# Attention softmaxes divided behind the weighted sums, both groups' scores in four banks, and the sink as a 37th key

## The chip, the cores and the metric

The kernel runs as one program on the 8 NeuronCores of one Trainium2 chip. Each core computes 4 of the 32 images and never talks to the others. The metric is the device time in microseconds of the slowest core. Each core has TensorE (PE, matrix products into the accumulation memory PSUM), VectorE (DVE), ScalarE (ACT), GpSimd (POOL) and SyncE (SP), each with its own instruction stream. They are ordered against each other by semaphores alone.

## The reference, cut to what matters

The reference is a small vision transformer with two layers on 96 x 96 images cut into patches of 16 x 16: 36 tokens of 192 features per image, 12 heads of 16. Layer 0 has attention with relative position tables and a routed mixture of small experts; layer 1 has causal attention with a learned sink and a quantised feed-forward layer. The change touches the two attentions:

```python
# layer 0 (the position tables are folded into q.k and into the values)
attn = softmax(q @ k.T * scale + q @ emb_k.T * scale)
out = attn @ v + attn @ emb_v
# layer 1
att = where(causal, q @ k.T * scale, -inf)
att = softmax(concatenate([sinks, att], axis=-1))[..., 1:]   # the sink takes a share, has no value
y = ((att @ v) @ W_proj + b_proj) * rezero
```

A softmax row is `exp(s - max) / sum(exp(s - max))`. Dividing by the sum can be done on the probabilities, or on `exp @ v` afterwards, since the sum belongs to the query alone.

## The kernel before

A core holds 144 tokens, as two groups `p` of two images (72 tokens, `GROUPS`, `GT`). The order of the work is written out by hand, one list per engine, and the lists are the blocks `tensor`, `scalar`, `vector`, `gpsimd` and `sync`. A wait in such a list holds everything behind it on that engine. Where PE would have nothing to do the list has `stay_warm(n, bank)`: n products of zeros, 512 columns each (L596), whose result nobody reads. PSUM has 8 banks of 512 fp32 columns.

The stages are: patch embedding (L694); layer norm; q, k and v of layer 0 (L720, L730, L752); attention 0; output projection (L778); layer norm; routing (L795 to L835); the experts as 128 units in sextets, each with a first product (L856), a gelu on ACT (L1081), spread weights (L882), a multiply on DVE (L1281) and a second product (L900); then q and k of layer 1 (L955, L959), attention 1, projection (L778) and the quantised feed-forward (L1309 to L1393).

The class `Attention` (L185 to L350) is used for both layers:

- `scores` (L213): per group, 24 small products of 36 x 36 into four banks, columns 0 to 107. Group 0 uses banks 0 to 3, group 1 banks 4 to 7. In layer 1 each bank first gets the causal mask by one product of 108 columns (L216).
- `shift` (L263): DVE takes each row's maximum (L267) and subtracts it, writing the differences to SBUF (L274). In layer 1 the sink enters by a small maximum (L271) and a small subtraction (L277).
- `scalar_exp` (L280): ACT's exponential over the group (L284), and over the sink's part (L287).
- `normalise` (L290): DVE sums the rows (L293), adds the sink's part (L298), inverts (L301) and multiplies every probability by its row's inverse (L305).
- `turn` (L227): PE transposes the probabilities in six pieces of 128 x 128 (L233). It waits for `normalise`. `copy_turned` (L308) moves the result to SBUF, 512 and 256 columns.
- `weighted_sums` (L241): 24 small products with the values (L249). `copy_sums` (L314) moves them to `UT`.

`vector` (L320) and `scalar` (L333) give each engine's order inside the attention: DVE does all of `shift` and `normalise` of group 0, then of group 1. In layer 0 the sums then go through `by_classes` (L738, 13 products of fp32 data, which the trace shows as 26 records) with one matrix for each position class; its result is copied to `OT0` by ACT (L1046) and DVE (L1177) and projected. In layer 1 the sums are projected at once, group by group.

Three other places matter. ACT's exponential needs its own function table. In layer 0 no line asks for it, and the load that is put in shows under L284; in layer 1 `preload(ACT.Exp, 3)` (L637) asks for it. The values are copied to SBUF by ACT in `copy_values` (L1033), after the first exponential. And during the experts ACT measures the weights of the later feed-forward in six pieces (L1093), one behind each second gelu from number `W_FROM` = 6 on; their totals are formed at sextet `W_AT` = 10 (L873) and the rounding on POOL (L1464 to L1469) starts from them. While attention 0 runs, POOL cuts the expert weights into three bf16 parts (L1416 to L1431).

## Time and profile before

| what | value |
|---|---|
| median of 3 runs | 128.69 us (127.39 to 129.42) |
| the profiled execution's own time | 127.22 us |
| its span (first to last instruction, slowest core) | 125.3 us |
| all cores' spans | 124.1 to 125.3 us |
| busy: PE, DVE, ACT, POOL | 110.3, 74.6, 59.9, 41.9 us |
| chain that ended last | PE 51%, DVE 20%, ACT 13%, DMA 9%, issue 3% |

The times in the views are microseconds from the first instruction of the span, on core 3 unless another is named. The profiled time is 1.92 us above its span; that rest lies around the program. PE's busy time includes the 142 products of zeros (37.1 us), so its share says little; the chain of waits is the view to start from.

### The profile page before, as it was taken

What the parts mean: (1) busy time and instruction counts of PE and PEld (TensorE: products, weight loads), DVE (VectorE), ACT (ScalarE), POOL (GpSimd) and SP (SyncE); (2) the same over time, 40 slices, a digit from 0 to 9 for tenths busy, and PEclk for the clock granted to TensorE, in tenths of its full rate; (3) what the DMA queues carried; (4) which work ended last, traced back from release to release, by engine and by line L of the source; (5) the groups of instructions that cost most, each with busy time, mean ns of one, the idle gap of its engine ahead of it and who ended that gap; (6) DMA issues with size and microseconds to landing.
All of it is one profiled execution on the core that took longest, in us unless ns stands there. A gap on an engine that the chain in (4) does not pass through costs nothing.

```text
span 125.3 us, 3268 instructions; the slowest of 8 cores (124.1 to 125.3 us)
## 1 busy us (share of the span) xinstructions
PE 110.3 (88%) x1369; PEld 67.5 (54%) x1369; DVE 74.6 (60%) x198; ACT 59.9 (48%) x134; POOL 41.9 (33%) x50
## 2 busy tenths in 40 slices
PE   3979899956999999989999999996799988999961
PEld 1447379723675454656566666543396656545430
DVE  5000801696316489993697777883713776794991
ACT  3100130624234666999687666605406351767720
POOL 3000049999900024289000089993300000002100
PEclk9999999999999999999999999999999999999999
DMA  3999983986789999910000000000000000000001
GB/s 106 201 235 245 412 309 101 268 189 149 209 201 290 312 308 304 337 60 5 0 0 0 5 0 5 0 0 5 0 0 3 5 0 5 0 0 0 3 5 35
DMA packets 4007, 13.51 MB, mean 108 GB/s; under 512 B 1096, under 2 KB 1752, under 8 KB 3480
## 3 DMA queue, kind: packets, MB, share of 16 engines
q1 hardware_dynamic: 3592, 12.19, 33.7%
q10 hardware_dynamic: 400, 1.11, 3.4%
q8 instruction: 11, 0.18, 0.6%
q14 instruction: 4, 0.03, 0.1%
HBM read 9.94 MB, written 0.11 MB: 80 GB/s over the span
## 4 chain that ended last, share of the span: by engine, by line
PE 51%; DVE 20%; ACT 13%; DMA 9%; issue 3%; POOL 1%; SPq 1%; DVEq 0%; POOLq 0%
DMA pack_first_f<-in_pack_first_f_dram 9%; PE banks L900 8%; PE banks L882 7%; PE banks L596 5%; PE banks L856 5%; PE banks L778 3%; ACT hidden L1081 3%; PE banks L720 3%; DVE a_probs L305 3%; PE banks L955 3%; PE banks L233 2%; PE banks L738 2%; ACT L637 2%; DVE a_row_sum L293 2%; ACT a_probs L284 2%
## 5 line engine op out<-in xcount | busy, mean ns | idle before, releaser
L596 PE MATMUL banks<-zeros 128*128 128x512 bf16 x142 | 37.1, 393 | 2.6 <-DVE zeros L1153 2.1
L1281 DVE TENSOR_TENSOR hidden<-hidden,banks 128x864 f32<-128x864 f32 (+1 forms) x22 | 22.0, 1024 | 4.4 <-PE banks L882 4.2
L1081 ACT ACTIVATE hidden<-banks 128x432 f32<-128x432 f32 (+1 forms) x43 | 20.3, 518 | 6.7 <-PE banks L856 6.6
L596 PEld LDWEIGHTS banks<-zeros 128*128 128x128 bf16 x142 | 12.9, 100 | 17.0 <-issue 2.2
L637 ACT ACT_TABLE_LOAD x9 | 11.5, 1283 | 2.3 <-issue 2.2
L856 PE MATMUL banks<-z_parts_by_row,w_parts_by_row 99*128 99x144 bf16 x128 | 12.1, 226 | 0.4 <-ACT hidden L1081 0.3
L900 PE MATMUL banks<-hidden,pack_w_f 128*16 128x144 f32 x256 | 12.0, 290 | 0.0
L882 PE MATMUL banks<-weight_parts_by_row,pack_experts_b 96*128 96x432 bf16 (+2 forms) x53 | 11.5, 314 | 0.6 <-ACT weight_parts_by_row L632 0.3
L856 PEld LDWEIGHTS banks<-z_parts_by_row,w_parts_by_row 99*128 99x128 bf16 x128 | 9.2, 97 | 3.4 <-ACT hidden L1081 1.4
L1473 POOL TENSOR_TENSOR y_gained<-y,pack_ffn_f 72x512 f32<-72x512 f32 x1 | 1.3, 1267 | 26.1 <-DVE y L1368 26.1
L148 ACT ACTIVATE ln_rstd<-ln_mean_var,pack_first_f 72x1 f32<-72x1 f32 x6 | 1.8, 295 | 13.0 <-DVE ln_mean_var L114 13.0
L1416 POOL CAST w_part<-pack_w_f 128x544 bf16<-128x544 f32 x4 | 2.4, 639 | 15.7 <-DMA pack_w_f<-in_pack_w_f_dram 15.7
L1464 POOL TENSOR_SCALAR pack_ffn_f<-pack_ffn_f,w_inverse 96x2048 f32<-96x2048 f32 (+1 forms) x2 | 2.9, 1439 | 12.8 <-DVE w_units L1279 12.8
L900 PEld LDWEIGHTS banks<-hidden,pack_w_f 128*16 128x16 f32 x256 | 5.2, 95 | 3.6 <-issue 0.7
L882 PEld LDWEIGHTS banks<-weight_parts_by_row,pack_experts_b 96*128 96x128 bf16 x53 | 3.6, 99 | 5.7 <-issue 3.6
L311 ACT COPY a_probs_by_key<-banks 128x512 f32<-128x512 f32 (+1 forms) x6 | 2.9, 516 | 7.5 <-PE banks L233 7.5
L1159 DVE TENSOR_TENSOR h<-banks,pack_first_f 72x192 f32<-72x192 f32 x2 | 0.7, 338 | 9.4 <-DMA pack_first_f<-in_pack_first_f_dram 9.4
L233 PE MATMUL banks<-pack_first_f,a_probs 128*128 128x128 f32 x24 | 3.5, 282 | 3.0 <-DVE a_probs L305 3.0
L694 PE MATMUL banks<-x_and_tok_w 128*72 128x192 f32 x24 | 5.3, 362 | 0.8 <-DMA x_and_tok_w<-in_emb_dram 0.8
L1469 POOL TENSOR_SCALAR w_in_rounded<-pack_ffn_f 96x2048 bf16<-96x2048 f32 x1 | 5.4, 5365 | 0.1
L1440 POOL TENSOR_TENSOR expert_exp<-expert_scores,best 128x320 f32<-128x320 f32 x2 | 1.5, 746 | 11.4 <-ACT expert_scores L1056 11.4
L694 PEld LDWEIGHTS banks<-x_and_tok_w 128*72 128x72 f32 x24 | 3.8, 160 | 2.8 <-DMA x_and_tok_w<-in_emb_dram 1.6
(188 smaller groups left out, 187.3 us busy)
## 6 DMA issues: line engine op xcount, KB each, us to landing
w_parts_by_row<-w_part SPq DMA_DIRECT2D x6, 512.0 KB, 5.3
pack_ffn_f<-in_pack_ffn_f_dram SPq DMA_DIRECT2D x1, 1760.0 KB, 14.7
pack_attention_f<-in_pack_attention_f_dram SPq DMA_DIRECT2D x1, 1452.5 KB, 16.7
pack_w_f<-in_pack_w_f_dram SPq DMA_DIRECT2D x1, 1088.0 KB, 14.2
pack_w_f<-in_pack_w_f_dram SPq DMA_DIRECT2D x1, 1024.0 KB, 8.5
pack_sums_f<-in_pack_sums_f_dram SPq DMA_DIRECT2D x1, 800.0 KB, 14.1
pack_qkv_f<-in_pack_qkv_f_dram ACTq DMA_DIRECT2D x1, 576.0 KB, 11.3
pack_experts_f<-in_pack_experts_f_dram SPq DMA_DIRECT2D x1, 512.5 KB, 5.1
```

Source lines behind the costliest of these rows:

```text
L233: last = self.nc.tensor.transpose(out, pair, self.ident[:, :])
L305: nc.vector.tensor_tensor(self.probs_of(p), self.probs_of(p), spread(self.by_head(den), 3, TOK), ALU.mult).then_inc(self.probs_ready, 1)
L596: nc.tensor.matmul(ps[:, bank, :], zeros[:, 0:128], zeros[:, :], start=True, stop=True)
L637: nc.scalar.activation(act_junk[0:1, column:column + 1], zeros[0:1, 0:1], function)
L694: last = nc.tensor.matmul(ps[0:GT, p, 0:E], emb[:, k, group(p)], emb[:, k, NT:NT + E], start=k == 0, stop=k == PK - 1)
L720: last = nc.tensor.matmul(ps[first_row:first_row + wide, bank, g * NT:(g + 1) * NT], held[w][:, a, g, :], xnT0[:, a, 0:NT], start=a == 0, ...
L856: last = nc.tensor.matmul(ps[:, t % 3, (u % 3) * NT:(u % 3 + 1) * NT], w_stack[:, s, c * 128:(c + 1) * 128], z_stack[:, s, :], start=True, ...
L882: last = nc.tensor.matmul(ps[:, pair_of_sextet(i) + b, at:at + len(run) * NT], held["sel"][:, row * 128:(row + 1) * 128], g_stack[:, n:n + ...
L900: last = nc.tensor.matmul(to[HP * j:HP * j + R_, :], held["W2"][:, u * R_:(u + 1) * R_], hidden[:, at_unit(u):at_unit(u) + NT], start=Fals ...
L1081: nc.scalar.activation(hidden[:, at:at + width], ps[:, t % 3, 0:width], ACT.Gelu_apprx_tanh).then_inc(gelu_done, 1)
L1281: nc.vector.tensor_tensor(own, own, ps[:, pair_of_sextet(i):pair_of_sextet(i) + wide[0], 0:wide[1]], ALU.mult).then_inc(mult_done, 1)
L1469: nc.gpsimd.tensor_scalar(w_q[k][:], w, ROUND, None, ALU.subtract).then_inc(w_rounded, 1)
```

## The change

`Attention` is rewritten so that nothing divides the probabilities. `turn` waits for the exponentials alone. DVE still sums the rows and inverts (`sum_up`), then copies each inverse 16 times into a tile `share`, and PE multiplies `share` with parts of the identity (`spread_shares`: three products of 72 columns for each group), so that the inverses stand in PSUM in the layout of the weighted sums. ACT copies them to SBUF, and DVE multiplies the sums by them: in layer 0 behind `by_classes`, in layer 1 while it moves the sums out of PSUM.

The scores of both groups go to banks 0 to 3, group 1 from column 128 on. `shift` of either group waits for both groups' scores, and DVE shifts both groups before it does anything else. In layer 1 the sink is a 37th key: `start_scores` writes mask and sink for both groups, ahead of the wait for q and k, by one product of 222 columns and one of 6 columns for each bank. ACT copies the values of layer 0 ahead of both exponentials. The transposed probabilities go to banks 4, 5 and 7, 6, the sums to 0, 1 and 2, 3, the values to bank 6. The weights' pieces start at gelu 8 and their totals at sextet 11. The first memset of PSUM covers 4 banks of 256 columns (before: 8 of 108). Three semaphores of the bias additions become one. No DMA is added or moved; one table in a pack grows from 108 to 111 columns. In the diff, `...` and `->` stand where a line is shortened.

```diff
-W_CHUNKS, W_CHUNK, W_FROM, W_AT = 4, 512, 6, 10
+W_CHUNKS, W_CHUNK, W_FROM, W_AT = 4, 512, 8, 11
...
+    def start_scores(self, pe):
+        ident, mask, ones = self.start
+        for j in range(4):
+            to = self.ps[:, j, 0:GROUPS * self.GROUP_COLS].rearrange("q (p x) -> q p x", p=GROUPS)
+            self.nc.tensor.matmul(to[:, :, 0:HG * self.keys], ident, spread(mask, 1, GROUPS), start=True, stop=False,
+                                  skip_group_check=True)
+            self.nc.tensor.matmul(to[:, :, TOK:HG * self.keys:self.keys], ones,
+                                  spread(self.sinks[0:1, j * HG:(j + 1) * HG], 1, GROUPS), start=False, stop=False,
+                                  skip_group_check=True)
...
     def turn(self, pe, p):
-        pe.wait_ge(self.probs_ready, p + 1)
+        pe.wait_ge(self.cleared, GROUPS)
+        pe.wait_ge(self.exp_ready, p + 1)
...
+    def spread_shares(self, pe, p, out):
+        pe.wait_ge(self.share_ready, p + 1)
+        queries = self.ident[:, :].rearrange("q (b x) -> q b x", x=QW)[:, :, 0:TOK]
+        for g in range(HG):
+            last = self.nc.tensor.matmul(images(out(g)), self.share[:, p, g, :, :].rearrange("q j d -> q (j d)"), queries,
+                                         start=True, stop=True)
+        last.then_inc(self.spread_done, 1)
...
     def shift(self, dve, p):
-        dve.wait_ge(self.scored, p + 1)
+        dve.wait_ge(self.scored, GROUPS)
...
-    def normalise(self, dve, p):
+    def sum_up(self, dve, p):
         dve.wait_ge(self.exp_ready, p + 1)
         reduce_sum(den, probs)          # the 37 keys in layer 1
         reciprocal(inverse, den)
+        tensor_copy(self.share[:, p, :, :, 0:HD], spread(self.inverse[:, p, :], 2, HD)) -> share_ready
-        tensor_tensor(probs, probs, den, ALU.mult) -> probs_ready
...
 PE, layer 0
                 attn0.scores(pe, 1)
-                values(xnT0, held["wv0"], v0_done)
+                values(xnT0, TOK, held["wv0"], v0_done)
+                stay_warm(3, 7)
                 pe.wait_ge(attn0.shifted, 1)
-                stay_warm(2, attn0.BANK[0] + 3)
-                for p in range(GROUPS):
-                    attn0.turn(pe, p)
-                    stay_warm(2, attn0.sums_bank(p))
-                    pe.wait_ge(v0_ready, 1)
+                stay_warm(3, 7)
+                pe.wait_ge(v0_ready, 1)
+                attn0.turn(pe, 0)
+                attn0.turn(pe, 1)
+                pe.wait_ge(attn0.shifted, GROUPS)
+                stay_warm(2, 1)
+                for p in range(GROUPS):
                     attn0.weighted_sums(pe, p)
-                    stay_warm((4, 2)[p], (0, 5)[p])
+                    stay_warm(2, (4, 7)[p])
+                for p in range(GROUPS):
+                    attn0.spread_shares(pe, p, lambda g: ps[0:4 * HD, 4, g * NT + p * GT:g * NT + (p + 1) * GT])
...
-                pe.wait_ge(o0_ready, 2)
-                for p in range(GROUPS):
+                for p in range(GROUPS):
+                    pe.wait_ge(o0_ready, p + 1)
                     project_out(p, held["wp0"], OT0, out0_done)
 PE, layer 1
-                stay_warm(3, 7)
+                attn1.start_scores(pe)
+                stay_warm(1, 7)
...
                 attn1.scores(pe, 0)
-                values(xnT2, held["wv1"], v1_done)
                 attn1.scores(pe, 1)
+                values(xnT2, TOK, held["wv1"], v1_done)
                 pe.wait_ge(attn1.shifted, 1)
-                stay_warm(5, attn1.BANK[0] + 3)
+                stay_warm(3, 7)
                 attn1.turn(pe, 0)
-                stay_warm(2, attn1.sums_bank(0))
+                stay_warm(2, 7)
                 pe.wait_ge(v1_ready, 1)
                 attn1.weighted_sums(pe, 0)
-                stay_warm(4, 0)
                 attn1.turn(pe, 1)
-                attn1.await_sums(pe, 0)
-                project_out(0, held["wp1"], UT1, out1_done)
+                for p in range(GROUPS):
+                    attn1.spread_shares(pe, p, lambda g: ps[:, 4 + p, g * GT:(g + 1) * GT])
                 attn1.weighted_sums(pe, 1)
-                stay_warm(2, 5)
-                attn1.await_sums(pe, 1)
-                project_out(1, held["wp1"], UT1, out1_done)
+                for p in range(GROUPS):
+                    stay_warm(2, 7)
+                    pe.wait_ge(o1_ready, 2 * p + 2)
+                    project_out(p, held["wp1"], OT1, out1_done)
 ACT, layer 0
+                copy_values(va0, v0_done, v0_ready)
+                attn0.scalar_exp(act, 0)
+                attn0.scalar_exp(act, 1)
+                attn0.copy_turned(act, nc.scalar.copy, 0, 1)
+                attn0.copy_turned(act, nc.scalar.copy, 1, 1)
+                attn0.copy_sums(act, nc.scalar.copy, 0, 0)
+                attn0.copy_sums(act, nc.scalar.copy, 0, 1)
+                attn0.copy_sums(act, nc.scalar.copy, 1, 0)
+                act.wait_ge(attn0.spread_done, GROUPS)
+                nc.scalar.copy(share0[:, :, :] ..., head_columns(4)[0:4 * HD, :]).then_inc(share0_ready, 1)
 ACT, layer 1
+                attn1.scalar_exp(act, 0)
+                copy_values(va1, v1_done, v1_ready)
+                attn1.copy_turned(act, nc.scalar.copy, 0, 0)
+                attn1.scalar_exp(act, 1)
+                attn1.copy_turned(act, nc.scalar.copy, 1, 0)
+                for p in range(GROUPS):
+                    act.wait_ge(attn1.spread_done, p + 1)
+                    nc.scalar.copy(share1[:, p, :], ps[:, 4 + p, 0:HG * GT]).then_inc(share1_ready, 1)
 DVE, layer 0
+                attn0.shift(dve, 0)
+                attn0.shift(dve, 1)
+                attn0.copy_turned(dve, nc.vector.tensor_copy, 0, 0)
+                attn0.sum_up(dve, 0)
+                attn0.copy_turned(dve, nc.vector.tensor_copy, 1, 0)
+                attn0.sum_up(dve, 1)
+                attn0.copy_sums(dve, nc.vector.tensor_copy, 1, 1)
+                dve.wait_ge(share0_ready, 1)
                 dve.wait_ge(o0_classed, 1)
+                for p in range(GROUPS):
+                    nc.vector.tensor_tensor(OT0[:, :, group(p)], head_columns(0) ... group(p), share0[:, :, group(p)], ALU.mult)
 DVE, layer 1
+                def shared_out(p):
+                    dve.wait_ge(attn1.summed, p + 1)
+                    dve.wait_ge(share1_ready, p + 1)
+                    for half in range(2):     # 64 rows each
+                        nc.vector.tensor_tensor(OT1[rows, :, group(p)], ps[rows, attn1.SUMS[p][half], 0:HG * GT] ...,
+                                                share1[rows, p, :] ..., ALU.mult).then_inc(o1_ready, 1)
+                attn1.shift(dve, 0)
+                attn1.shift(dve, 1)
+                attn1.copy_turned(dve, nc.vector.tensor_copy, 0, 1)
+                attn1.sum_up(dve, 0)
+                attn1.sum_up(dve, 1)
+                attn1.copy_turned(dve, nc.vector.tensor_copy, 1, 1)
+                for p in range(GROUPS):
+                    shared_out(p)
```

## Rows read from the trace of the kernel before

**Rows 1.** Chain of waits in attention 0: start, length, what it went through.
```profile
23.34 0.62 DVE a_row_max L267
...
26.12 1.02 DVE a_probs L305
...
33.88 2.58 PE banks L738 x26
...
36.48 0.61 DVE OT L1177
...
37.14 2.18 PE banks L778 x12
```

**Rows 2.** Timeline of ACT in attention 0: start, busy, line, operation, idle before.
```profile
21.70 0.58 ACT L1031 COPY QT<-banks 128x216 f32<-128x216 f32 x2 [2.96 <-PE banks L752]
22.30 1.28 ACT L284 ACT_TABLE_LOAD   x1
24.62 0.56 ACT L284 ACTIVATE a_probs<-a_probs 128x432 f32<-128x432 f32 x1 [1.04 <-DVE a_probs L274]
25.33 0.48 ACT L1036 COPY va<-banks 128x384 f32<-128x384 f32 x1
```

**Rows 3.** Timeline of PE in attention 0.
```profile
22.67 1.06 PE L222 MATMUL banks<-KT,QT 32*36 32x36 f32 x96 [0.19 <-DVE QT L1172]
23.66 1.59 PE L730 MATMUL banks<-pack_qkv_f,xnT 96*64 96x96 f32 x32
...
27.18 0.88 PE L233 MATMUL banks<-pack_first_f,a_probs 128*128 128x128 f32 x6 [1.39 <-DVE a_probs L305]
...
32.69 0.62 PE L249 MATMUL banks<-a_probs_by_key,va 36*32 36x36 f32 x48 [0.18 <-DVE a_probs_by_key L311]
```

**Rows 4.** Groups of instructions by form, whole span: busy us, mean ns, idle before.
```profile
L1281 DVE TENSOR_TENSOR hidden<-hidden,banks 128x864 f32<-128x864 f32 x21 | 21.7, 1051 | 4.4 <-PE banks L882 4.2
...
L293 DVE TENSOR_REDUCE a_row_sum<-a_probs 128x12 f32<-128x432 f32 x4 | 2.4, 603 | 2.8 <-ACT a_probs L284 2.8
L311 ACT COPY a_probs_by_key<-banks 128x512 f32<-128x512 f32 x4 | 2.3, 586 | 7.5 <-PE banks L233 7.5
...
L301 DVE RECIPROCAL a_row_sum<-a_row_sum 128x12 f32<-128x12 f32 x4 | 0.9, 228 | 0.1
...
L620 DVE CAST weight_parts<-expert_exp 128x320 bf16<-128x320 f32 x1 | 0.3, 327 | 0.0
```

**Rows 5.** Chain of waits, routing and first sextets.
```profile
49.39 1.28 ACT L637
50.69 0.20 ACT act_junk L637
...
54.35 0.61 ACT w_in_rounded L1093 x2
```

**Rows 6.** Chain of waits in attention 1.
```profile
95.63 0.35 PE banks L216 x4
...
96.59 0.62 DVE a_row_max L267
...
108.75 0.42 DVE h L1309
```

**Rows 7.** Timeline of DVE in attention 1.
```profile
99.78 0.61 DVE L305 TENSOR_TENSOR a_probs<-a_probs,a_row_sum 128x432 f32<-128x432 f32 x1
...
106.23 0.41 DVE L1309 SCALAR_TENSOR_TENSOR h<-banks,pack_attention_f,h_and_bias 72x192 f32<-72x192 f32 x1 [0.64 <-PE banks L778]
...
107.73 0.35 DVE L1319 TENSOR_REDUCE f_max<-x_gained 72x1 f32<-72x192 f32 x1
```

**Rows 8.** Timeline of POOL.
```profile
28.29 5.11 POOL L1431 TENSOR_TENSOR w_part<-pack_w_f,w_part 128x544 bf16<-128x544 f32 x4
...
88.18 0.99 POOL L1405 TENSOR_TENSOR h_and_bias<-h,bp_times_rezero 72x384 f32<-72x384 f32 x1 [2.44 <-DVE h L1290]
```

**Rows 9.** Core 2, last stretch: us, PE busy, granted clock, DMA share, GB/s.
```profile
124.00:125.10 1.10, 0.00 (x0) 0.50 0.18 50
```

More of the change, by code:

```diff
@@ L209, in gpsimd @@
         for p in range(GROUPS):
-            self.nc.gpsimd.memset(self.probs[p][:, :].rearrange("q (h x) -> q h x", x=QW)[:, :, TOK:QW],
+            self.nc.gpsimd.memset(self.probs[p][:, :].rearrange("q (h x) -> q h x", x=QW)[:, :, self.keys:QW],
                                   0.0).then_inc(self.cleared, 1)
+        if self.sinks is not None:
+            self.nc.gpsimd.memset(self.share[:, :, :, :, HD:], 0.0).then_inc(self.cleared, 1)
+    def start_scores(self, pe):
[7 more added lines that the diff above has]
+                                  skip_group_check=True)
     def scores(self, pe, p):
-        if self.start is not None:
-            for j in range(4):
-                self.nc.tensor.matmul(self.ps[:, self.BANK[p] + j, 0:HG * TOK], self.start[0], self.start[1], start=True,
-                                      stop=False, skip_group_check=True)
+        cols = p * self.GROUP_COLS
         for g in range(HG):
@@ L311, in copy_turned @@
         copy(self.pt[p][:, first:last, :].rearrange("k n q -> k (n q)"),
-             self.ps[:, self.BANK[p] + half, 0:(last - first) * 128]).then_inc(self.turned_copied, 1)
+             self.ps[:, self.TURNED[p][half], 0:(last - first) * 128]).then_inc(self.turned_copied[p], 1)
     def copy_sums(self, eng, copy, p, half):
@@ L316, in copy_sums @@
         rows = slice(64 * half, 64 * (half + 1))
[L317 to L347 removed]
+        copy(self.UT[rows, :, group(p)], self.ps[rows, self.SUMS[p][half], 0:HG * GT].rearrange(
+            "f (g q) -> f g q", g=HG)).then_inc(self.sums_copied[p], 1)
     def await_sums(self, eng, p):
[L350 removed]
+        eng.wait_ge(self.sums_copied[p], 2)
 def free_size(shape):
@@ L723, in _, with values @@
                     last.then_inc(done, 1)
-                def values(xnT, w, done):
+                def values(xnT, step, w, done):
                     for b in range(IMAGES):
@@ L1150, in _ @@
             def _(dve):
-                nc.vector.memset(ps[:, :, 0:HG * TOK], 0.0)
+                nc.vector.memset(ps[:, 0:4, 0:2 * Attention.GROUP_COLS], 0.0)
                 nc.vector.memset(zeros[:, :], 0.0).then_inc(zeros_ready, 1)
@@ L1433, in _ @@
                 await_pack(pool, "sums0")
[L1434 removed]
+                add_bias(hb0, h0, h0_ready, held["bp0"][:, :])
                 def centre(h):
```

167 lines of the change are left out of this document (65 added, 102 removed).

## The prediction

> **What bounds the kernel now.** I read the chain of waits first. Through attention 0 it goes along DVE's softmax, twice: the maximum at 23.34, group 0's division at 26.12 (1.02 us), much later the position product at 33.88 (2.58), the copy to `OT0` at 36.48 and the projection at 37.14 (2.18) [rows 1]. In attention 1 the chain runs from the mask products at 95.63 over the maximum at 96.59 to the second group's residual at 108.75 [rows 6]. The reader is to see that each group's softmax (max, subtract, exp, sum, invert, divide) is finished before PE may turn it, and that group 1 starts behind group 0. Then I read each engine's own list: what stands ahead of an instruction sets its start now that waits go [rows 2, 3, 7]. Span, own time and median are 125.3, 127.22 and 128.69 us: the own time is 1.47 below the median. I make the sum against the own time and apply the difference to the median.
>
> **Attention 0, step by step.** PE's 48 score products show as 96 records in 1.06 us, so both groups are scored at 22.67 + 1.06 = 23.73 [rows 3]. DVE, which now waits for both, starts its maximum at 23.76 instead of 23.34 [rows 1]: +0.4. Max and subtraction are about 0.61 each with the gap, four of them: 26.2.
>
> ACT is the first place where I choose. Its list has the values' copy first. Their products end at 23.66 + 1.59 = 25.25 [rows 3], the copy takes 0.48 [rows 2], so it ends at 25.76. The exponential's table takes 1.28 to load; before, it stood directly behind the last copy of q, at 22.30, in time in which ACT had nothing to do [rows 2]. It was not put earlier, though ACT sat idle for 2.96 ahead of those copies [rows 2]; I read from this that the load goes directly ahead of the first instruction that needs it. That is now behind the values' copy: load 25.76 to 27.04, exponentials of 0.56 [rows 2] to 27.6 and 28.1. Had the load stayed in front of the copy, they would end at 26.3 and 26.9. The load costs 1.3 on the path; its cover, the wait for the subtraction, is gone. I take the whole 1.3; the other end is 0. The trace shows no wait behind a load: 49.39 + 1.28 leads to an activation at 50.69 [rows 5]. The Trainium skill, page "ScalarE: Activation LUTs", section "What ACT_TABLE_LOAD costs", adds a drain of 1.38 us to every load; by it the exponentials, and the sum, would come 1.4 later still, and the row speaks against it.
>
> PE turns group 0 from 27.63, 0.88 for six pieces and 0.12 between their starts [rows 3]: four pieces stand at 28.3, group 1's at 29.0 and 29.2. DVE copies 512 columns; from the 0.61 for 432 [rows 1] that is 0.69 in proportion, so 29.0. Then `sum_up(0)`: 0.60 and 0.23 [rows 4] and the new copy of 192 elements. No row has this copy. The nearest is DVE's cast of 320 elements inside SBUF, 0.33 [rows 4]: I take 0.3, with 0.2 and 0.4 as ends. On top comes POOL. Group 0's division took 1.02 while POOL worked [rows 1] and 0.61 when it did not [rows 7], so a DVE instruction with SBUF operands lost 0.4. The new copy has them too, and POOL's four subtractions at L1431 run from 28.29 for 5.11 us, 1.3 each [rows 8]. I take 0.2 for each of the two copies (ends 0 and 1.3, a whole POOL instruction). So `share(0)` is ready at 30.35, and DVE copies the turned group 1 (0.69) to 31.0. PE's 48 records of sums take 0.62 [rows 3]: 31.65. Its two zero products and `spread_shares` follow. A spread is six records; priced by L738's 2.58 for 26, 0.1 each [rows 1], a group is 0.6 and both are 1.2 (ends 0.2, by the score products' 1.06 for 96 records [rows 3], and 1.2). DVE meanwhile does `sum_up(1)` and has `share(1)` at 32.3. PE: 31.6 + 0.43 + 0.6 = 32.6, then 33.1, where `by_classes` starts; the last sums are copied by 32.7. Before it was 33.88: 0.8 earlier. Behind `by_classes` a product of 216 columns by group (about 0.36, half of the 0.61 with its fixed part) takes the place of the 0.61 copy ahead of the projection [rows 1]: another 0.2. **Attention 0 gives 1.0** (ends: -0.9, with both copies 1.1 later and PE's slack of 0.3; +2.2, with the load hidden). ACT's copy of the shares (0.5) lies beside `by_classes`' 2.58.
>
> **The experts.** The first weight piece stands in the chain with 0.61 at 54.35 [rows 5]. Moved two gelus on, it leaves the place where ACT is late after its table load [rows 5]. I take 0.4, since PE's queue is the next to be late (ends 0 and 0.7). The later totals shift POOL's rounding by one sextet, (21.7 + 4.4) / 21 = 1.2 [rows 4]; POOL then stood idle for 2.44 before its next work [rows 8], so it costs nothing, and 1.2 at most if that cover were gone. The pack with these weights was there at 54.35 [rows 5], and ACT now asks for it two gelus on and 1.0 earlier, at about the same time: no wait. SP's queue keeps its order, and nothing in it is released by what changes.
>
> **Attention 1.** POOL is idle here, and the table is loaded by its own line. `start_scores` replaces two zero products (0.43) and 0.35 of masks [rows 6]: eight products, for which I take 0.45 for 4 x 222 columns and 0.4 for the sink's (ends 0.4 and 1.6, the latter at 0.1 for each record). Scores start 0.1 later, both end after 1.06 [rows 3]; the maximum moves from 96.59 [rows 6] to 97.05. Then, with the rows' durations: subtractions end at 98.3 and 99.5; exp(0) 98.9; PE is free of values and zeros at 99.05, group 0 turned at 99.95; ACT's copy of 512 columns (0.59 [rows 4]) 100.35; sums(0) 101.05; exp(1) 100.9; group 1 turned 101.85. DVE: copy 100.4, `sum_up(0)` 101.55 and `sum_up(1)` 102.7 (0.60, 0.23 and 0.3 each), copy of 256 columns 103.1. DVE is the bound here. Sums(1) 103.8; the products with the shares, 0.36 for each half: 103.8 and 104.6. The projection of group 0 starts behind two zero products at 104.3, takes half of 2.18 [rows 1], and DVE's string for group 0 lasts 1.85 (106.23 to 107.73 + 0.35 [rows 7]): 105.4 + 1.85 = 107.3, where group 1's residual starts, before at 108.75. **It gives 1.5** (ends 0.3 and 2.2). The three sink instructions saved (0.17 and 0.16 on DVE) are in this. The start's larger memset (1024 for 864 columns) adds 0.1 ahead of the first zeros, hidden by the first load. The semaphores' merging costs nothing.
>
> **Sum:** 1.0 + 0.4 + 1.5 = 2.9 us. 127.22 - 2.9 = 124.3 against the own time, 128.69 - 2.9 = **125.8** against the median.
>
> **Rivals.**
> - *The load is hidden.* It stands ahead of the copy after all. For it: ACT is idle before 25.25. Against: [rows 2]. 1.1 more, PE being next: 124.7. Chance 0.15.
> - *The share copies are held by POOL.* For it: 1.02 against 0.61 [rows 1, 7]. Each of two copies loses up to 1.3 instead of 0.2; at 0.9 each, minus PE's slack of 0.3, 1.1 less: 126.9. Against: the seen loss was 0.4, not a whole instruction. Chance 0.12. The Trainium skill, page "SBUF — State Buffer", section "Who interferes with whom", has a rule that speaks against this change: VectorE and GpSimd share a port pair as an exclusive lock, held for a whole instruction. The 0.4 seen here is part of one, which that rule allows.
> - *Attention 1 gains nothing.* The two `sum_up` in a row, then the copy, then DVE's string for group 0 make DVE the bound; if each small step costs 0.15 more (ten of them), 1.5 is gone: 127.3. Chance 0.12.
> - *The change doesn't do what it says.* Both groups wait for both scores and shifts, so what is cut from the chain only moves in front of it, and both attentions end as before; only the experts' 0.4 stays: 128.3. Against: the two divisions of 1.0 do leave. Chance 0.06.
> - *Slower: PE's clock falls.* PE waits for exp(0) for 1.3 and for the shares, with fewer zero products than before. Core 2 shows a granted clock of 0.50, the 1.2 GHz level, in a stretch without products [rows 9]. Doubling turn, sums, spreads and projections in attention 1 (0.9 + 0.6 + 1.2 + 2.2 = 4.9) gives 125.8 + 4.9 = 130.7. It decides once doubled work exceeds 2.9. Against: the clock held before across an idle 1.39 [rows 3]. Chance 0.05.
>
> **How the numbers follow.** The forecast has 0.50; its own range is 124.6 to 127.0, and the median of three runs moves by some 0.5. The range for 8 in 10 reaches from 123.8 (load hidden, bounds in its favour) to 127.9. 2% is 2.57 us, or 126.1, about what a measurement of this kernel can tell from no change. Faster: 0.15 of the hidden load, 0.36 of the forecast, 0.04 of others: 0.55. Slower: 0.04 of the clock and 0.02 unnamed: 0.06. Same: 0.39.
>
> **What would show it.** In attention 0's timeline of ACT, a table load between the values' copy and the first exponential, and exp(0) starting near 27.0; the copy to `share` at 0.3 to 0.5 there and 0.3 in attention 1; `by_classes` near 33.1; the projection near 36.0. In attention 1, maximum at 97.05 less 1.4 for what came before, and 11.6 instead of 13.1 us from the first mask product's old place to the last residual. The forecast is wrong if the load lies ahead of the copy, if a share copy takes over 1 us, or if the granted clock shows 0.5 in either attention.

## The result, and the profile after

The changed kernel takes **126.59 us** (median of 20 runs), the kernel before 127.98 us (median of 20). The ratio is 0.9877, with a 95% interval of 0.9846 to 0.9908: a gain of 1.2%, clear of zero, but less than the 2% that I had put at the boundary of "faster", so by the forecast's own classes it is "same", to which I had given 0.39, and not "faster", with 0.55. Times here are medians of all runs, while ratios leave out slow runs (over 1.5% above the kernel's fastest, or with half of the chip's cores slower at a lower clock), so the two can differ. The time lies inside the range of 123.8 to 127.9, but the gain of 1.39 us is just under half of the 2.9 us that the sum gave. Part of why the time itself came near is luck: the median of 20 runs before lies 0.7 us below the median of three from which I subtracted.

The profiled execution of after took 126.98 us. First the cores of it: span and mean granted TensorE clock.

```profile
core 1: 123.4 us, clock 1.000
...
core 4: 125.2 us, clock 0.982
...
core 6: 124.9 us, clock 0.982
```

Cores 4 and 6 are 1.8 and 1.5 us longer than the median of the other six (123.4). Since the metric is the slowest core, I compare stretch by stretch, as the median over the eight cores of one profiled execution. The stretches are cut at the same work in every kernel: A from layer 0's first score product to its second residual, B from there through routing and experts to the copy of the combined result, C from there to layer 1's first score product, D to the second residual of layer 1 (L1309 before, L1318 after), E to the last result.

| us | A attention 0 | B experts | C to the scores | D attention 1 | E feed-forward | sum |
|---|---|---|---|---|---|---|
| before | 16.60 | 45.36 | 11.21 | 12.84 | 14.17 | 100.18 |
| after | 16.36 | 44.75 | 12.43 | 11.53 | 14.00 | 99.07 |
| difference | -0.24 | -0.61 | +1.22 | -1.31 | -0.17 | -1.11 |
| forecast | -1.0 | -0.4 | +0.1 | -1.6 | 0 | -2.9 |

(The forecast's 1.5 for attention 1 is C and D together.) On cores 4 and 6 D is 13.1. The medians of the runs differ by 0.3 more than this sum. Where that lies isn't shown: the start of stretch A differs between the cores of one execution by 0.8 to 2.0 us, and the metric takes the slowest core of each run.

**Attention 0.** ACT's timeline on core 4 has what [rows 2] has of before: start, busy, line, operation, idle before.

```profile
24.68 0.48 ACT L1026 COPY va<-banks 128x384 f32<-128x384 f32 x1 [3.09 <-PE banks L715]
25.17 1.28 ACT L301 ACT_TABLE_LOAD   x1
26.47 1.02 ACT L301 ACTIVATE a_probs<-a_probs 128x432 f32<-128x432 f32 x2
```

The load stands between the values' copy and the exponentials, with no gap behind it: 25.17 + 1.28 = 26.45, and the exponential starts at 26.47. DVE and POOL on the same core:

```profile
28.45 0.59 DVE L305 TENSOR_REDUCE a_row_sum<-a_probs 128x12 f32<-128x432 f32 x1
...
29.34 0.92 DVE L316 COPY a_share<-a_sums_inverse 128x192 f32<-128x192 f32 x1
...
31.66 0.96 DVE L316 COPY a_share<-a_sums_inverse 128x192 f32<-128x192 f32 x1
```

```profile
28.92 4.77 POOL L1459 TENSOR_TENSOR w_part<-pack_w_f,w_part 128x544 bf16<-128x544 f32 x4
```

The new copies (L316) take 0.92 and 0.96 us. POOL's line is four instructions of about 1.2 us; one of them runs when each copy begins, and the copy ends 0.12 us behind its end (30.26 behind 30.14, 32.62 behind 32.50). The same instruction in attention 1, where POOL has nothing to do, takes 0.26 (core 1, both groups):

```profile
100.72 0.26 DVE L316 COPY a_share<-a_sums_inverse 128x192 f32<-128x192 f32 x1
```

On core 3 the first copy happens to begin just ahead of the end of one of POOL's instructions (29.92) and is free; the second, at 31.44, takes 0.96. There stretch A is 15.83, while the forecast's 1.0 off core 3's own 16.67 would be 15.7.

```profile
29.77 0.27 DVE L316 COPY a_share<-a_sums_inverse 128x192 f32<-128x192 f32 x1
```

**The start of the scores of layer 1.** The chain of waits on core 1, whose clock held (start, length, what it went through); it answers to [rows 6]:

```profile
93.24 0.10 PE banks L225
93.34 0.31 PE banks L227 x2
93.65 0.20 PE banks L225
93.85 0.31 PE banks L227 x2
...
95.19 0.32 PE banks L581
95.52 1.00 PE banks L237 x68
```

The four pairs of mask (L225) and sink (L227) take 93.24 to 95.19, that is 1.95 us, where I had priced 0.85. Each sink product, 6 columns wide, costs 0.31. The timeline of the weight loads shows two loads of a 1 x 128 fp32 row of ones ahead of each, 0.29 together, nearly the whole 0.31.

```profile
93.27 0.29 PEld L227 LDWEIGHTS banks<-pack_attention_f,all_ones 1*128 1x128 f32 x2 [0.45 <-issue]
93.58 0.10 PEld L225 LDWEIGHTS banks<-pack_attention_b,pack_choice_b 128*128 128x128 bf16 x1
```

**The clock behind them.** Stretches of core 4 (us, length, PE busy, granted clock, DMA share, GB/s) and the values' products there:

```profile
94.00:96.00 2.00, 1.75 (x45) 1.00 0.00 0
96.00:98.00 2.00, 2.00 (x92) 0.69 0.04 8
98.00:100.00 2.00, 1.67 (x21) 0.50 0.00 0
100.00:102.00 2.00, 1.82 (x24) 0.96 0.00 0
```

```profile
96.68 2.85 PE L715 MATMUL banks<-pack_attention_f,xnT_and_ones 97*64 97x96 f32 x32
```

The granted clock falls to 0.50, the 1.2 GHz level, behind the small sink and score products, and comes back near 100. The values' products take 2.85 us; on core 1, at 2.4 GHz, they take 1.59. With the three products of zeros behind them, the turning of group 0 starts 3.77 us behind the values' start (96.68 to 100.45), on core 1 2.18 (96.44 to 98.62). That is the 1.6 us by which D is longer on core 4 and, alike, on core 6.

### The profile page after: what moved, and what is told of

The parts are those of the page before. It is cut to its first block, busy times and chain, and to the rows that moved or that the text cites. A ratio compares the mean times of both kernels' runs of the same rounds, so it can differ in the third digit from the quotient of the medians.

```text
span 125.2 us, 3297 instructions; the slowest of 8 cores (122.9 to 125.2 us)
## 1 busy us (share of the span) xinstructions
PE 111.5 (89%) x1379; PEld 72.1 (58%) x1391; DVE 74.6 (60%) x197; ACT 58.6 (47%) x130; POOL 41.5 (33%) x51
## 3 DMA queue, kind: packets, MB, share of 16 engines
q10 hardware_dynamic: 400, 1.11, 3.9%
## 4 chain that ended last, share of the span: by engine, by line
PE 69%; DVE 19%; ACT 6%; issue 4%; DVEq 0%; ACTq 0%
PE banks L581 10%; PE banks L890 8%; PE banks L872 8%; PE banks L846 5%; PE banks L679 4%; PE banks L715 3%; PE banks L705 3%; PE banks L945 3%; PE banks L768 3%; PE banks L274 2%; PE banks L723 2%; PE banks L237 2%; PE banks L249 2%; DVE scores_marked L1229 2%; PE banks L737 1%
## 5 line engine op out<-in xcount | busy, mean ns | idle before, releaser
L581 PE MATMUL banks<-zeros 128*128 128x512 bf16 x124 | 32.9, 397 | 4.1 <-DVE zeros L1154 2.3
L622 ACT ACT_TABLE_LOAD x9 | 11.5, 1283 | 2.3 <-issue 2.1
L872 PE MATMUL banks<-weight_parts_by_row,pack_experts_b 96*128 96x432 bf16 (+2 forms) x53 | 11.5, 314 | 0.6 <-DVE weight_parts_by_row L617 0.6
L148 ACT ACTIVATE ln_rstd<-ln_mean_var,pack_first_f 72x1 f32<-72x1 f32 x6 | 1.8, 295 | 14.2 <-DVE ln_mean_var L114 14.2
L1492 POOL TENSOR_SCALAR pack_ffn_f<-pack_ffn_f,w_inverse 96x2048 f32<-96x2048 f32 (+1 forms) x2 | 2.9, 1436 | 13.1 <-DVE w_units L1288 13.1
L679 PE MATMUL banks<-x_and_tok_w 128*72 128x192 f32 x24 | 5.8, 388 | 0.0
L292 DVE TENSOR_REDUCE a_row_max<-banks 128x12 f32<-128x432 f32 (+1 forms) x4 | 2.4, 608 | 4.4 <-PE banks L237 4.4
L322 DVE COPY a_probs_by_key<-banks 128x512 f32<-128x512 f32 (+1 forms) x4 | 2.2, 552 | 4.4 <-PE banks L249 4.4
## 6 DMA issues: line engine op xcount, KB each, us to landing
pack_ffn_f<-in_pack_ffn_f_dram SPq DMA_DIRECT2D x1, 1760.0 KB, 14.3
```

Source lines behind the costliest of these rows:

```text
L581: nc.tensor.matmul(ps[:, bank, :], zeros[:, 0:128], zeros[:, :], start=True, stop=True)
L622: nc.scalar.activation(act_junk[0:1, column:column + 1], zeros[0:1, 0:1], function)
L679: last = nc.tensor.matmul(ps[0:GT, p, 0:E], emb[:, k, group(p)], emb[:, k, NT:NT + E], start=k == 0, stop=k == PK - 1)
L872: last = nc.tensor.matmul(ps[:, pair_of_sextet(i) + b, at:at + len(run) * NT], held["sel"][:, row * 128:(row + 1) * 128], g_stack[:, n:n + ...
```

## The experiments

Ten kernels were run, on three chips; each is compared with the kernel before on its own chip. Stretches are given in the letters of the table above. "Cores at a low clock" are cores whose mean clock in a run is 0.985 or less. That mean also contains what the clock does before and behind the kernel's work, so it is a count to compare, not a place.

### The table asked for ahead of the values' copy

```diff
+                preload(ACT.Exp, 9)
                 act.wait_ge(va0_started, 1)
                 copy_values(va0, v0_done, v0_ready)
```

> The changed kernel with one more line: ACT asks for the exponential's table right behind its copies of q, ahead of the values' copy in layer 0. Theory A (the table load behind the values' copy stands on the path of attention 0): the first exponential starts 1.2 to 1.3 us sooner after the score products (3.3 instead of 4.5 us), DVE's whole string follows, and the span from the score products to the second residual falls from 16.4 to about 15.3 us; the kernel is 1.0 us faster than the changed one. Rival B (PE's own list, its zero products and the share products, sets the end of attention 0): the exponential comes sooner, the second residual does not, and the time stays within 0.3 us.

Measured: 126.06 us, ratio 0.9714 (0.9644 to 0.9784). The ratio rests on two runs of six, 123.91 and 124.22; the other four took 126.0 to 127.7, so I go by the stretches. A falls from 16.36 to **14.65**, the medians of B to E stay. ACT's timeline on core 3:

```profile
21.34 1.28 ACT L622 ACT_TABLE_LOAD   x1
...
24.38 0.48 ACT L1026 COPY va<-banks 128x384 f32<-128x384 f32 x1 [1.54 <-PE banks L715]
24.76 1.05 ACT L301 ACTIVATE a_probs<-a_probs 128x432 f32<-128x432 f32 x2
```

The load now lies in ACT's idle time, and the exponentials follow the copy at once. The first exponential starts 3.05 us behind the first score product instead of 4.46: 1.4 us, for which I had 1.3 in the sum. The other 0.3 of the 1.7 come in behind it: with the whole string earlier, the first share copy meets less of POOL's work (0.26 to 0.63 on seven cores, 1.08 on one, where the change has 0.27 to 1.01). In the kernel before the load ran at 22.30, while the exponential waited for DVE's subtraction until 24.62 [rows 2]; in the change it ran behind the values' copy. So in both kernels the load stands ahead of the exponential's own wait, but behind the instruction that comes before it in ACT's list, and behind that one's wait.

### The share copies of layer 0 on ACT

```diff
-        copy on DVE, in sum_up
+    def share_by_scalar(self, act, p):
+        act.wait_ge(self.steps, 4 + 2 * p)
+        self.nc.scalar.copy(self.share[:, p, :, :, 0:HD]..., spread(self.inverse[:, p, :], 2, HD)).then_inc(self.share_ready, 1)
```

> The changed kernel, but in layer 0 ACT and not DVE copies the inverses into the share tile. Theory A (the copy on DVE is held until POOL's running instruction ends, 0.5 to 0.7 us each time): on ACT each copy takes 0.3 to 0.4 us with POOL just as busy, DVE's copy of the turned group 1 starts 0.7 to 1.0 us sooner, and the position products start 0.7 us sooner after the score products (10.3 instead of 11.1 us). The kernel is about 0.7 us faster than the changed one. Rival B (a copy with a repeated source element is slow by itself beside any work): ACT's copy is as long as DVE's, 0.9 us, and nothing is gained.

Measured: 125.96 us, ratio 0.9862 (0.9812 to 0.9913). A falls from 16.36 to **15.35**, on all cores between 15.34 and 15.60, 1.0 where I expected 0.7. On core 0 ACT takes 0.35 for each copy, with POOL as busy as before:

```profile
29.29 0.35 ACT L323 COPY a_share<-a_sums_inverse 128x192 f32<-128x192 f32 x1 [0.25 <-DVE a_sums_inverse L309]
```

The whole ratio hardly moves. In four of the six runs, the profiled one among them, the slowest core is one at a low clock (in the profile core 5, with 13.1 in D), which hides what the others gain; the stretch shows the gain by itself.

### POOL's last pass waits for the shares

```diff
                 pool.wait_ge(w1_cut, 3)
+                pool.wait_ge(attn0.share_ready, GROUPS)
```

> The changed kernel, but POOL's last four subtractions of attention 0's time wait until both share copies on DVE are done. Theory A (POOL's running instruction holds the copy): both copies take 0.26 us on all eight cores, as in layer 1 where POOL is idle, and the position products start about 0.6 us sooner after the score products. The bias addition on POOL comes some 3 us later and then holds the first residual, so the total gains nothing or loses up to 1 us. Rival B (the copy is slow for another reason, such as ACT or PE reading at the same time): the copies stay at 0.75 to 1.0 us.

Measured: 129.61 us, ratio 1.0149 (1.0075 to 1.0222), from two runs. All share copies take 0.26: with POOL quiet the copy on DVE is short. The position products start 10.23 us behind the first score product instead of 11.06 (medians), 0.8 us sooner; with ACT copying it was 10.06, so 0.8 of that experiment's 1.0 were POOL's hold and 0.2 the work taken off DVE. That is the third side of the same proof (POOL at work and DVE copying, POOL at work and ACT copying, POOL quiet and DVE copying). A itself falls only to 15.80, since the bias addition on POOL, now late, holds the first residual, as expected; core 3:

```profile
37.48 0.35 DVE L1192 TENSOR_TENSOR h<-banks,h_and_bias 72x192 f32<-72x192 f32 x1 [1.49 <-POOL h_and_bias L1433]
```

What makes the kernel slower I had not expected. The chain of waits on core 3 shows it:

```profile
35.33 1.18 POOL w_part L1460
36.51 0.02 issue
36.53 0.55 SPq L649
...
40.37 15.66 DMA pack_ffn_f<-in_pack_ffn_f_dram
56.03 0.02 issue
56.05 0.72 ACT w_in_rounded L1087 x2
```

POOL's parts end later, SP's transfers of them stand ahead of the feed-forward weights in SP's queue, and these land at 56.03, when ACT already asks for them. B goes up to 49.1 on that core, while three cores keep 44.7 to 44.8. The queue that my forecast passed with "no wait" has no room on every core for parts that end 4.2 us later (POOL's last subtraction ends at 36.5 on core 3, in the change at 32.3).

### The sinks written by DVE

```diff
-            matmul(to[:, :, TOK:HG * self.keys:self.keys], ones, spread(self.sinks[0:1, ...], 1, GROUPS), ...)   # four
+    def write_sinks(self, dve):
+        self.nc.vector.tensor_copy(to[:, :, :, TOK:HG * self.keys:self.keys], spread(self.by_head(self.sinks[:, :]), 2, GROUPS))
```

The copy stands behind the layer norm, ahead of the wait for k, and the masks' products leave the sinks' columns out.

> The changed kernel, but the sink's score column is written into the four banks by one DVE copy of 24 elements while DVE is idle, and the mask products leave that column out; PE's eight records for the sink are gone. Theory A (each sink product costs 0.31 us, since two loads of 128 weights stand behind 6 columns of work, and PE, with so little to multiply, then has its clock taken down on some cores): the stretch from the combined experts to the score products falls from 12.4 to about 11.2 us, and no core shows a mean granted clock of 0.982 or less with a span 1.8 us longer; time 1.3 us less on each core and up to 3 us less in the runs in which a core had fallen. Rival C (the clock falls because of the zero products that the change removed and the wait for the exponential, not because of the sink): the stretch falls alike, but about one core in twelve still shows 0.982.

Measured: 125.06 us, ratio 0.9768 (0.9712 to 0.9824). C falls from 12.43 to **10.93**, which is 0.28 below the kernel before. PE's timeline on core 0, and DVE's copy of all sinks on core 1:

```profile
94.93 0.55 PE L227 MATMUL banks<-pack_attention_b,pack_choice_b 128*128 128x216 bf16 x4
```

```profile
89.54 0.19 DVE L233 COPY banks<-pack_attention_f 128x24 f32<-128x24 f32 x1
```

Four mask products take 0.55 instead of 1.95 with the sinks between them; DVE's one copy is 0.19 in time in which it had nothing to do. And the clock held: no core at a low clock in any of 6 runs (0 of 48), against 15 of 160 in the runs of after and 7 of 88 in those of the kernel before on this chip.

### The sinks' products twice

```diff
             self.nc.tensor.matmul(to[:, :, TOK:HG * self.keys:self.keys], ones, ...)
+            self.nc.tensor.matmul(to[:, :, TOK:HG * self.keys:self.keys], ones, ...)
```

> The changed kernel with each of the four sink products issued twice, so the sink counts double in layer 1. Theory A (a sink product costs 0.31 us of PE time and is time in which PE hardly multiplies, so its clock falls on more cores): the stretch from the combined experts to the scores grows by 1.25 us to 13.7, and more than one core in ten shows a mean granted clock of 0.985 or less; time about 1.2 to 2.5 us more. Rival C (the clock has nothing to do with the sink's products): the stretch grows alike, but as few cores as in the changed kernel, 15 of 160, have fallen.

This kernel counts the sink twice, so its result is not the reference's; only its time is used.

Measured: 129.28 us, ratio 1.0115 (1.0075 to 1.0155). C is 13.33, 0.90 above after where I expected 1.25, so 0.23 for each further sink product, with the same weights, and not 0.31; and 22 of 40 cores are at a low clock. In the profile five of eight cores fall to 0.50 near 96 to 97; core 0 is one:

```profile
97.05 2.65 PE L718 MATMUL banks<-pack_attention_f,xnT_and_ones 97*64 97x96 f32 x32
```

Counted by stretch D of the profiled executions, where a fall shows as 12.8 to 14.2 instead of 11.5 (13.1 with the products once): of the 32 cores of the four kernels with the sinks on DVE (this study's last three below among them) none is long, of 40 cores of five kernels with the sinks' products once 5 are, and with them twice five of eight fall. So these products bring the fall in attention 1; no fall shows there either in the 16 cores of the kernel before and its variant below, which have no such products. They are not the only cause of a low clock: the count over whole runs is 0 of 48 for the sinks on DVE alone, but 7 of 48 and 2 of 48 in the two kernels with all three mendings, in places that their profiled executions don't show. What it is in them, their few columns or the loads between them, these runs don't tell apart.

### The weights' pieces, alone and undone

```diff
-W_CHUNKS, W_CHUNK, W_FROM, W_AT = 4, 512, 8, 11
+W_CHUNKS, W_CHUNK, W_FROM, W_AT = 4, 512, 6, 10
```

on the changed kernel, and the reverse on the kernel before.

> The changed kernel with the weight pieces back behind gelu 6 and their totals at sextet 10, as before the change. Theory A (the piece behind gelu 6 stood on the path while ACT was late after its table load): the stretch from the second residual of layer 0 to the combined experts goes back from 44.75 to 45.36 us, and the kernel is 0.6 us slower than the changed one. Rival B (the 0.6 us came from other things that end sooner): the stretch stays at 44.75.

> The kernel before with nothing changed but the weight pieces behind gelu 8 and the totals at sextet 11. Theory A: the same stretch falls from 45.36 to 44.75 us, all else stays, and the kernel is 0.6 us (0.5%) faster than before: about half of what the whole change gave. Rival B: no change. Its profile may also show where a core's clock falls in a kernel that has no product for the sink.

Measured: the changed kernel with the old numbers 127.38 us, ratio 0.9938 (0.9894 to 0.9982), B 45.35; the kernel before with the new numbers 127.06 us, ratio 0.9937 (0.9903 to 0.9971), B 44.75. So the 0.61 in B comes from these numbers alone, in either kernel. The chain of the second on core 3, which answers to [rows 5], passes from ACT to PE soon behind the table load's gelus:

```profile
49.84 1.23 ACT hidden L1081 x3
...
51.79 0.53 PE banks L882 x2
```

Before, ACT kept the chain to the gelus at 54.96, the pieces' 0.61 at 54.35 [rows 5] among them.

The kernel before with late pieces also gave a look at the clock in attention 0 of the old order. Core 2:

```profile
26.00:28.00 2.00, 1.50 (x8) 1.02 (x8) 1.57 (x3) 0.76 (x3) 1.95 (x3) 0.75 1.04 227
28.00:30.00 2.00, 1.67 (x51) 1.08 (x51) 1.33 (x3) 0.90 (x3) 1.92 (x4) 0.50 0.48 83
```

(us, length, busy of PE, weight loads, DVE, ACT and POOL, granted clock, DMA share, GB/s.) What the fall cost there isn't shown: A is 17.12 on this core, but also on core 6 of the same execution, whose clock stayed at 1.00 all through attention 0. Core 6 is long for another reason, and so are three cores of the kernel before (17.28, 17.34 and 16.85 on cores 0, 6 and 7, all at 1.00 there). On these four cores the second group's division takes 1.60, where most take 1.02 and all take 0.61 in attention 1; core 2 here had 1.35 for its first one. Core 0 before:

```profile
28.46 1.60 DVE L305 TENSOR_TENSOR a_probs<-a_probs,a_row_sum 128x432 f32<-128x432 f32 x1
```

It ends 0.46 us behind the end of one of POOL's instructions (30.06 behind 29.60), as the 1.02 do on the other cores of that execution: the old order paid POOL too. Low clocks are about as frequent in the runs before (31 of 368 cores over the three chips) as after (15 of 160).

### The three mendings together

First with the pieces two gelus and one sextet later still (`W_FROM` 10, `W_AT` 12):

> The changed kernel with all three mendings: the table asked for ahead of the values' copy, the shares copied by ACT in layer 0, the sink written by DVE. The weight pieces start two gelus later still (10, totals at sextet 12), so that they don't wait for their transfer when attention 0 ends sooner. Theory A: attention 0 goes from 16.4 to about 14.2 us, the stretch to attention 1's scores from 12.4 to 10.9, together 3.7 us less than the changed kernel, so 122.9 us and a ratio of 0.96 or less to the kernel before. Rival B (the mendings hide behind one another, or the transfer of the feed-forward weights holds the experts): the experts' stretch grows beyond 44.75 us and the total gains less than 3 us.

Measured: 124.54 us, ratio 0.9645 (0.9596 to 0.9693), from three of six runs (the other three took 125.3 to 125.7). A is 14.33, 2.0 below the change where the two mendings alone gave 1.7 and 1.0: less than their sum, since with both the chain is PE's own list, as the last experiment has it. D is 11.52 to 11.53 on every core of the profiled execution; but C is 11.31, not 10.93. The timelines of POOL and DVE on core 3 say why: the rounding ends at 86.08, the bias addition follows it without a gap, and the last instruction of DVE's layer norm (L120) ends at 87.27, 0.11 behind it.

```profile
83.95 2.13 POOL L1513 TENSOR_SCALAR w_out_rounded<-pack_ffn_f 128x768 bf16<-128x768 f32 x1
86.05 1.11 POOL L1449 TENSOR_TENSOR h_and_bias<-h,bp_times_rezero 72x384 f32<-72x384 f32 x1
```

```profile
86.41 0.86 DVE L120 TENSOR_SCALAR ln_xn<-h,ln_mean_var,ln_rstd 72x192 f32<-72x192 f32 x1
```

So the three alone, with `W_FROM` 8 and `W_AT` 11 as in the change:

> The three mendings together (the table asked for ahead of the values, the share copies of layer 0 on ACT, the sinks written by DVE), with the weights' pieces and totals where the change has them (from gelu 8, totals at sextet 11). Theory: in the run of the three with the totals at sextet 12, POOL's rounding ended late and its bias addition overlapped DVE's layer norm, 0.4 us; here the stretch from the experts' result to layer 1's scores is 10.93 instead of 11.31, attention 0 14.3 and attention 1 11.5, so the ratio to the kernel before is 0.961 (0.955 to 0.967). Rival: the 0.38 is noise of the stretch or the pieces cost the experts more here: 0.965 or above.

Measured: **122.73 us, ratio 0.9588 (0.9539 to 0.9638)**, the ratio from four of six runs (the other two took 127.62 and 129.70); stretches 14.14, 44.75, 10.93, 11.52, 14.00. POOL again waits before the bias addition, and C is back at 10.93:

```profile
83.74 0.99 POOL L1449 TENSOR_TENSOR h_and_bias<-h,bp_times_rezero 72x384 f32<-72x384 f32 x1 [1.23 <-DVE h L1313]
```

```profile
84.95 0.38 DVE L120 TENSOR_SCALAR ln_xn<-h,ln_mean_var,ln_rstd 72x192 f32<-72x192 f32 x1
```

The two kernels differ by those numbers alone. On all eight cores the second L120 takes 0.86 with the late totals and 0.38 here, and the first 0.37 there and 0.48 here: together 0.38, which is what C lost. So the cause is once more a DVE instruction held until POOL's ends. This kernel is 4.1% faster than the one before and, by the two ratios, 2.9% faster than the change.

### Fewer products of zeros

In the three mendings the chain of attention 0 is PE's own list, products of zeros included (core 2). Six of them are left out here:

```diff
                 pe.wait_ge(attn0.shifted, GROUPS)
-                stay_warm(2, 1)
                 for p in range(GROUPS):
                     attn0.weighted_sums(pe, p)
-                    stay_warm(2, (4, 7)[p])
```

> As the run of the three mendings, and six zero products of attention 0 are left out (two ahead of the weighted sums, two behind each group's). In the trace of the three mendings the whole chain of attention 0 is PE's own list, zeros included. Theory: with the zeros gone PE waits for the copies of the turned probabilities instead, so of their 1.5 us between 0.5 and 1.2 come back: attention 0 13.2 to 13.8 instead of 14.3, ratio 0.955. Rival: the clock falls in attention 0 (granted 0.50 in the timeline of a core), as the products that remain are small, and attention 0 is as long as with the zeros or longer, ratio 0.965 or above. Second rival: the copies of ACT and DVE are the bound just behind PE, less than 0.3 comes back.

Measured: 122.84 us, ratio 0.9618 (0.9578 to 0.9659). Attention 0 is 13.6 to 13.7 on four cores, 13.9 to 14.3 on three, and 15.27 on core 2, where the clock fell:

```profile
30.00:32.00 2.00, 2.00 (x27) 0.65 0.99 225
32.00:34.00 2.00, 1.80 (x14) 0.50 0.92 168
```

Both the theory and the first rival came true, on different cores. On the four short cores about 0.4 of the 1.5 us of zeros come back (13.6 to 13.7 against 13.97 to 14.14 on the five short cores with the zeros). On the three of 13.9 to 14.3 the clock held, but PE stood still for 0.30 to 0.62 in the middle of the second group's sums, for nothing that the profile shows; with the zeros in place three cores pause alike and have 14.6 to 14.8. And 17 of 72 cores are at a low clock, against 9 of 96 in the two kernels of three mendings with the zeros. The two ratios, 0.9618 and 0.9588, lie within each other's intervals: with eight cores and the slowest counted, no gain is left.

## Why the prediction was right, and where it was wrong

Two of the three signs that I had named for a wrong forecast appeared: one share copy took 1.01 us (core 6), and the granted clock showed 0.50 in attention 1 on cores 4 and 6. The range held all the same, but not because the sum was right: of its parts, attention 1 behind the scores, the spreads and the table load came out near, the share copies and `start_scores` did not.

**The table load: right.** I took the load's 1.3 as wholly on the path, directly behind the values' copy, and the timeline has it so, with the exponentials 4.46 to 4.50 us behind the first score (forecast 4.4). Undoing it brought them 1.4 forward, and attention 0 1.7 with what it changed for the share copies. The rival "the load is hidden" was wrong. No drain stood behind the load here either (0.02 us to the exponential), as [rows 5] had it.

**The share copies: the term was mis-sized, and its rival was the truth.** I took 0.3 for the copy and 0.2 for POOL. The copy by itself is 0.26, but over the 16 of them in attention 0 POOL made it 0.27 to 1.01, and 14 took 0.74 or more. I priced POOL by the division of core 3, 1.02 against 0.61 [rows 1, 7], and took the 0.4 between them as an argument against the rival. The other cores of the same execution have other prices: on cores 0, 6 and 7 the second division took 1.60, a loss of 1.0, nearly a whole instruction of POOL. So the rival's price stood in the trace of the kernel before. The row sum L305, also reading SBUF beside POOL, lost nothing (0.59 for 432 columns, 0.61 for 444 in attention 1). The copy waited for the end of POOL's running instruction, and all 16 ended 0.12 behind it. The Trainium skill, page "SBUF — State Buffer", section "Who interferes with whom", states that DVE's copies can take the port pair that it shares with GpSimd, that `tensor_reduce` never does, and that whoever issues first holds the pair for its whole instruction. The trace and the experiments agree with it: POOL's instruction was first each time, the copy waited it out, and the row sum did not. POOL's hold was worth 0.8 us of the position products' start, and moving the copies to ACT gave 1.0, against the 1.1 that the rival took off; it deserved more than 0.12. My sum had the position products 10.4 us behind the first score product, with 0.2 for POOL on the path, that of the first copy. They start at 10.23 with POOL quiet, as the sum has it without that 0.2, and at 11.06 with POOL at work. So 0.6 of the 0.76 that attention 0 gained less than forecast is this term; the rest I don't place. The bound of 1.3 for POOL's share of one copy held.

**The spreads: right.** I took 1.2 for both groups; L274 takes 1.11 in the chain of core 4. In layer 1, 128 columns of weights instead of 64, they take 1.49 to 1.69.

**The experts: right in its mechanism, short by 0.2.** 0.4 taken, 0.61 measured, inside the ends of 0 and 0.7. PE became late next, as said. The rounding's later end cost nothing at sextet 11; one sextet later it did.

**Attention 1 behind the scores: right.** Scores to maximum 1.11 (forecast 1.06), and to the second residual 11.53 where I had 11.3. The rival "attention 1 gains nothing" had the outcome right, since C and D together gave 0.09, but not the cause: the small steps took 0.2, and the rest went ahead of the scores.

**`start_scores`: the step that failed.** I took 0.45 + 0.4 with an upper end of 1.6; it takes 1.95, outside its ends. I had priced the sinks' products by records of other products (0.1 each at most), which stream at least 36 columns. Here 6 columns go with two fp32 loads (0.29), and the two records of a sink product cost 0.31. Of the 1.5 for attention 1, 1.1 went here, and 0.2 into the small steps behind: together 0.09 was left.

**The clock: the slower rival came in part.** Its place was attention 1, but not by its cause: not idle time and missing zeros but the sinks' products ahead of the scores, without which the fall stays away (0 of 32 cores in D). Its price was 1.6 instead of 4.9, since it holds through the values' products and the zeros behind them and is over by the turning, and it comes only on some cores. Without cores 4 and 6 the longest core of the profiled execution would have 123.8 instead of 125.2, so the execution some 125.6 instead of 126.98.

**The balance.** 2.9 forecast; less 0.76 in attention 0, plus 0.21 in the experts, less 1.41 in attention 1, plus 0.17 in the feed-forward, which I had not priced: 1.1. That 0.17 lies in the feed-forward's first products (six of them 1.47 us in the chain before, 1.31 after), and on core 1 the traces show why: before, the first group's quantised input was ready at 111.58 and PE turned it only at 112.03, behind 18 products of zeros; after, it was ready at 110.13 and turned at 110.21, since the zeros had started earlier against the residual.

## What to carry to other kernels

- Look at the weight loads when a product streams few columns: here a product of 6 columns cost its loads (0.29 of 0.31 us), and another engine's copy into the accumulation memory may be free.
- When a copy from SBUF to SBUF is put on DVE, look at what POOL does at that moment, and take the other engine's whole instruction as its price. One core's row doesn't stand for it: look at the same row on all eight, as a wait of this kind depends on where the other engine happens to be.
- When a wait moves ahead of an activation, ask where the table load now stands. Judge a change of eight cores by stretches over all of them: here stretch D gained 1.3 us, and C lost 1.2 of it by a step that I had priced at nearly nothing.

## What the runs showed of the hardware that I had not expected

- A 192-element copy between SBUF tiles on DVE, 0.26 us by itself, takes 0.74 to 1.01 in 14 of 16 cases beside POOL's instructions of about 1.2, and each of the 16 ends 0.12 behind one of POOL's; the same on ACT takes 0.35 beside them. The division of two SBUF operands (0.61) took up to 1.60, and the layer norm's L120 0.86 for 0.38, in the same way.
- The granted clock fell while the profile counts PE as busy: 1.75 of 2.00 us and 2.00 of 2.00 us on core 4 in the stretches ahead of and around the fall. Busy time at that point was small products and weight loads.
- The fall in attention 1 costs 1.6 us, where PE's list is the bound. One in attention 0 of the old order left its core no longer than another whose clock had held (17.12 both).
